# The next sequence's in-projection and convolutions inside the last head group of a decoder layer

### What does this kernel compute?

```python
x = x + mamba(layernorm(x))
x = x + attention(layernorm(x), ctx)      # causal, 16 heads of 16, plus cross-attention
x = x + moe(layernorm(x))                 # starts with a layernorm of its own

def mamba(h):
    x, z = split(in_proj_w @ h.T)                     # 512 channels each
    x = silu(conv4(x) + conv_b)                       # depthwise, 4 taps, causal
    dt_in, B, C = split(x_proj_w @ x)                 # 64, 16, 16 rows
    delta = softplus(dt_w @ dt_in + dt_b)
    h_t = exp(delta * A) * h_{t-1} + delta * B * x    # 16 states for each channel
    return out_proj_w @ ((sum_n C * h_t + D * x) * silu(z))

def moe(x):
    xn = layernorm(x) * gamma + beta
    abel = gelu(xn @ abel_w + abel_b)
    w = softmax(top2(xn @ gate_w + gate_b))           # 2 of 8 experts
    m = sum_e w_e * (gelu(xn @ ew1[e] + eb1[e]) @ ew2[e] + eb2[e])
    m = m @ expm(g0) @ expm(g1) @ expm(g2)
    gate = sigmoid(concat(abel, m) @ gc_w + gc_b)
    return x + abel * (1 - gate) + m * gate
```

### Which lines change?

- The next sequence's first norm, its transposes, the x half of its in-projection and the four convolutions move from `entry` into the last head group of `attend`. TensorE runs the transposes in step 4 and one or two products in each of steps 5 to 10. VectorE copies the products to SBUF (ScalarE did so before) and convolves them.
- From the second step of the last group on, in every attention, the ring of score banks has five banks and not three.
- In `entry`, TensorE runs the x-projection ahead of the projection of the heads. The gate half of the in-projection runs behind the logits, and ScalarE's gate Silus behind the Gelu.
- The two norms of the third part share one Newton chain for both inverse roots: the second variance is taken as v2 = var + EPS * (var + EPS), and the scale of the second norm is the product of the two roots and of var + EPS.
- The copy of the routing weights goes from VectorE to ScalarE, and the dot products of the Abel branch with the gate vector into the expert stage.

The first sequence keeps its order, but for the split of the product loop. Declarations, the placing of tiles and all but the head of longer removed stretches are left out:

```diff
@@ -459,6 +460,17 @@
+        def convolve(dve, link, src, dst, m):
+            dve.wait_ge(S["xp_ready"], m + 1)
+            link(nc.vector.tensor_scalar(dst[:, m, :], src[:, m, 0:T], conv_w[:, m, 0:1], conv_b[:, m:m + 1],
+                                         ALU.mult, ALU.add))
+            for j in range(1, DCONV):
+                ins = nc.vector.scalar_tensor_tensor(dst[:, m, :], src[:, m, j:j + T], conv_w[:, m, j:j + 1],
+                                                     dst[:, m, :], ALU.mult, ALU.add)
+                if j < DCONV - 1:
+                    link(ins)
+            ins.then_inc(S["xc_ready"], 1)
@@ -701,8 +713,12 @@
                     link(nc.vector.tensor_tensor(rest, rest, part[:, :, 0:DM], ALU.add))
-                    if b == 0:
-                        link(nc.vector.tensor_scalar(ab_all[:, :, DM], abel_gate[:], gcb[:, 0:1], -1.0, ALU.add, ALU.mult))
+                    told = abel_gate[:, TT * b:TT * (b + 1)]
+                    for t in range(TT):
+                        link(nc.vector.tensor_tensor_reduce(out=turn_out, in0=part[:, t, 0:DM], in1=gcw[:, 0:DM],
+                                                            scale=1.0, scalar=0.0, op0=ALU.mult, op1=ALU.add,
+                                                            accum_out=told[:, t:t + 1]))
+                    link(nc.vector.tensor_scalar(part[:, :, DM], told, gcb[:, 0:1], -1.0, ALU.add, ALU.mult))
                     nc.vector.tensor_tensor(part, part, bias_all[:, TT * b:TT * (b + 1), :], ALU.subtract)\
@@ -775,6 +791,7 @@
             begins, ends = b < NB, b >= 1
+            GATE_BANKS = (7, 1, 2, 3) if ends else (1, 2, 3, 4)
@@ -815,7 +832,7 @@
                     if begins:
-                        pool.wait_ge(S["bc3_ready"], 2)
+                        pool.wait_ge(S["fxT_mm"], 2)
                     pool.wait_ge(S["fxn_ready"], TT)
@@ -920,33 +937,49 @@
                     pe.wait_ge(load_w, 16 * len(FIRST))
-                if begins:
-                    to_columns(pe, xnE, TT * ends, 0)
+                def gates_in():
                     if ends:
-                        spread_sums()
-                    pe.wait_ge(S["xT_ready"], 2 + 2 * ends)
...
+                        pe.wait_ge(S["abel_pre"], TT)
+                    for m in range(DT):
+                        if not ends:
+                            pe.wait_ge(S["xp_ready"], m + 1)
                         for k in range(KM):
-                            last = mm(bank((2 + m) % 5), in_w[:, k, m * P:(m + 1) * P], xT[:, k, :],
+                            last = mm(bank(GATE_BANKS[m]), in_w[:, k, (DT + m) * P:(DT + m + 1) * P], xT[:, k, :],
                                       k == 0, k == KM - 1)
                         last.then_inc(S["inproj_mm"], 1)
-                if begins:
+                def steps_in():
                     pe.wait_ge(S["xp_ready"], DT)
...
+                if b == 0:
+                    to_columns(pe, xnE, 0, 0)
+                    pe.wait_ge(S["xT_ready"], 2)
+                    for m in range(DT):
+                        for k in range(KM):
+                            last = mm(bank((2 + m) % 5), in_w[:, k, m * P:(m + 1) * P], xT[:, k, :],
+                                      k == 0, k == KM - 1)
+                        last.then_inc(S["inproj_mm"], 1)
+                    gates_in()
+                    steps_in()
+                elif begins:
+                    spread_sums()
+                    steps_in()
+                    project()
+                if begins:
                     pe.wait_ge(S["dtin_ready"], 1)
                     for m in range(DT):
-                        pe.wait_ge(S["z_ready"], m + 1)
+                        if b == 0:
+                            pe.wait_ge(S["z_ready"], m + 1)
                         mm(bank(1 + m), dt_w[:, m * P:(m + 1) * P], dtin[:], True, True).then_inc(S["dt_mm"], 1)
...
                     abel()
+                if begins and ends:
+                    gates_in()
                 if not begins:
@@ -977,30 +1010,42 @@
                     bias(range(8))
-                if begins:
-                    act.wait_ge(S["xT_mm"], 2 + 2 * ends)
+                def inputs_in(m):
+                    act.wait_ge(S["xc_ready"], m + 1)
+                    nc.scalar.activation(xs[:, m, :], xc[:, m, :] if b == 0 else xs[:, m, :], ACT.Silu)\
+                        .then_inc(S["xs_ready"], 1)
+                def gates_out(m):
+                    act.wait_ge(S["inproj_mm"], DT + m + 1)
+                    nc.scalar.activation(zs[:, m, :], bank(GATE_BANKS[m]), ACT.Silu).then_inc(S["z_ready"], 1)
+                def rows_out():
+                    act.wait_ge(S["xdbl_mm"], 1)
+                    nc.scalar.activation(dtin[:], bank(0)[0:RK], ACT.Copy).then_inc(S["dtin_ready"], 1)
+                    nc.scalar.activation(b_src[:], bank(0)[RK:RK + NS], ACT.Copy).then_inc(S["b_src_ready"], 1)
+                    nc.scalar.activation(bc3[0:2 * NS], bank(0)[RK:RK + 2 * NS], ACT.Copy).then_inc(S["bc_hi"], 1)
+                if b == 0:
+                    act.wait_ge(S["xT_mm"], 2)
                     nc.scalar.activation(xT[:, 0, :], bank(0), ACT.Copy).then_inc(S["xT_ready"], 1)
...
                     for m in range(DT):
-                        act.wait_ge(S["xc_ready"], m + 1)
-                        nc.scalar.activation(xs[:, m, :], xc[:, m, :], ACT.Silu).then_inc(S["xs_ready"], 1)
...
+                        inputs_in(m)
+                        gates_out(m)
+                    act.wait_ge(load_w, 16 * len(FIRST))
+                    act.wait_ge(id_ready, 2)
+                    for m in range(DT):
+                        nc.scalar.activation(D_wide[:, m, :], ident[:], ACT.Copy, scale=D_skip[:, m:m + 1])
+                    nc.scalar.activation(table_at[:], dt_b[:, 0:1], ACT.Exp)
+                    rows_out()
+                elif begins:
+                    for m in range(DT):
+                        inputs_in(m)
+                    rows_out()
                     nc.scalar.activation(table_at[:], dt_b[:, 0:1], ACT.Exp)
                 if begins:
-                    act.wait_ge(S["xdbl_mm"], 1)
-                    nc.scalar.activation(dtin[:], bank(0)[0:RK], ACT.Copy).then_inc(S["dtin_ready"], 1)
...
@@ -1022,9 +1067,15 @@
                     nc.scalar.activation(ab[:, :, 0:DM], ab[:, :, 0:DM], ACT.Gelu).then_inc(S["abel_ready"], 1)
-                if begins:
+                    if begins:
+                        for m in range(DT):
+                            gates_out(m)
+                        nc.scalar.activation(table_at[:], dt_b[:, 0:1], ACT.Exp)
+                    act.wait_ge(S["wT_mm"], 1)
+                    nc.scalar.activation(selT[:], bank(6)[0:NE], ACT.Copy).then_inc(S["wT_ready"], 1)
+                if b == 0:
                     link(nc.scalar.activation(table_at[:], dt_b[:, 0:1], ACT.Exp))
-                else:
+                elif not begins:
                     bias(range(NQ - TT, NQ))
@@ -1044,48 +1095,31 @@
-                def norm_first():
+                def norms():
                     for t in range(TT):
...
                     fed(ins)
-                    fed(nc.vector.tensor_scalar(fvar[:, 0, :], fmv[:, :, 1], EPS, None, ALU.add))
-                    inverse_root(fed, fvar[:, 0, :], froot[:, 0])
+                    v, w = fvar[:, 0, :], fvar[:, 1, :]
+                    fed(nc.vector.tensor_scalar(v, fmv[:, :, 1], EPS, None, ALU.add))
+                    fed(nc.vector.scalar_tensor_tensor(w, v, EPS, fmv[:, :, 1], ALU.mult, ALU.add))
+                    inverse_root(fed, fvar[:], froot[:])
                     for t in range(TT):
-                        nc.vector.tensor_scalar(xnF[:, t, :], x1[:, t, :], fmv[:, t, 0:1], froot[:, 0, 1, t:t + 1],
+                        nc.vector.tensor_scalar(xnF[:, t, :], x1[:, t, :], fmv[:, t, 0:1], froot[:, 1, 0, t:t + 1],
                                                 ALU.subtract, ALU.mult).then_inc(S["fxn_ready"], 1)
-
-                def norm_second():
...
+                    fed(nc.vector.tensor_tensor(fscale[:], v, froot[:, 1, 0, :], ALU.mult))
+                    fed(nc.vector.tensor_tensor(fscale[:], fscale[:], froot[:, 1, 1, :], ALU.mult))
                     dve.wait_ge(S["fxn_ready"], TT)
                     for t in range(TT):
-                        nc.vector.tensor_scalar(xn2[:, 0, t, 0:DM], xnF[:, t, :], froot[:, 1, 1, t:t + 1], None,
+                        nc.vector.tensor_scalar(xn2[:, 0, t, 0:DM], xnF[:, t, :], fscale[:, t:t + 1], None,
                                                 ALU.mult).then_inc(S["fxn_ready"], 1)
...
-
-                def conv(m):
...
@@ -1144,13 +1178,6 @@
                     fed(nc.vector.tensor_tensor(base[:], base[:], counted[:, TT, :], ALU.add))
-                    dve.wait_ge(S["wT_mm"], 1)
-                    nc.vector.tensor_copy(selT[:], bank(6)[0:NE]).then_inc(S["wT_ready"], 1)
...
```

(112 more changed lines are left out.)

6 lines of the change are left out of this document (removed).

### What does the profiler show before the change?

How to read it: one execution, slowest core, us unless ns; L and a number is a source line. 1 busy time by engine, 2 the same in 40 slices (tenths; PEclk the granted TensorE clock), 3 DMA queues, 4 the chain that set the end, 5 groups by cost and what they waited for, 6 DMA issues and landing times. The chain is left out here.

```text
span 1775.6 us, 19509 instructions
## 1 busy us (share of the span) xinstructions
PE 1464.0 (82%) x6552; PEld 720.0 (41%) x6552; DVE 1274.5 (72%) x2013; ACT 820.6 (46%) x1590; POOL 645.1 (36%) x630
## 2 busy tenths in 40 slices
PE   5697889995998799878988899946687998499895
PEld 2354422242554222244543232422242224388784
DVE  5998588748995888389986886699958872443324
ACT  3643336756453367664434467443333674222121
POOL 2565332303864413108643232057643131212220
PEclk9899979997999899998998899989997998599998
DMA  4950452003002531021005420030044202257744
GB/s 119 343 170 1 116 131 59 15 12 135 16 1 70 141 73 35 14 96 56 1 22 137 89 59 26 10 129 7 0 116 107 59 15 85 74 168 248 237 131 142
DMA packets 128068, 153.87 MB, mean 87 GB/s; under 512 B 19109, under 2 KB 107694, under 8 KB 125920
## 3 DMA queue, kind: packets, MB, share of 16 engines
q1 hardware_dynamic: 124224, 143.96, 28.0%
q0 software_dynamic: 3744, 8.66, 1.3%
HBM read 102.82 MB, written 50.99 MB: 87 GB/s over the span
## 5 line engine op out<-in xcount | busy, mean ns | idle before, releaser
L171 PE MATMUL PS<-arena 128*32 128x512 f32 (+10 forms) x4150 | 833.1, 450 | 78.0 <-DVE maxs L1865 21.8
L171 PEld LDWEIGHTS PS<-arena 128*32 128x32 f32 (+3 forms) x4150 | 364.3, 128 | 522.0 <-ACT arena L1833 205.2
L1833 ACT ACTIVATE arena<-PS 128x512 f32<-128x512 f32 (+3 forms) x768 | 362.1, 550 | 251.7 <-PE PS L171 250.7
L1415 POOL TENSOR_TENSOR arena<-arena 128x1024 f32<-128x1024 f32 x124 | 292.7, 2362 | 204.8 <-DVE arena L1438 106.5
L1861 DVE TENSOR_REDUCE maxs<-PS 128x1 f32<-128x1024 f32 x256 | 298.2, 1215 | 44.1 <-PE PS L171 44.0
L1438 DVE TENSOR_TENSOR_SCAN arena<-PS,arena 128x1024 f32<-128x1024 f32 x128 | 292.2, 2283 | 0.2
L1387 ACT ACTIVATE PS<-arena,A_neg 128x511 f32<-128x511 f32 x256 | 166.3, 682 | 189.0 <-DVE arena L1438 188.8
L171 PE MATMUL PS<-arena,ident 128*128 128x512 f32 (+1 forms) x560 | 248.7, 569 | 5.4 <-DVE arena L1447 5.4
L1575 POOL TENSOR_SCALAR_AFFINE_SELECT arena<-arena 128x128 f32<-128x128 f32 x256 | 72.6, 296 | 262.4 <-ACT arena L1833 257.9
L1447 DVE TENSOR_TENSOR arena<-arena,PS 128x1024 f32<-128x1024 f32 x128 | 156.2, 1221 | 6.8 <-PE PS L171 2.5
L171 PEld LDWEIGHTS PS<-arena,ident 128*128 128x128 f32 x560 | 106.1, 193 | 88.9 <-issue 72.2
(11 more groups left out here) (266 smaller groups left out, 1576.6 us busy)
## 6 DMA issues: line engine op xcount, KB each, us to landing
arena<-in_ew SPq DMA_DIRECT2D x46, 512.0 KB
arena<-stack_parts SPq DMA_DIRECT2D x288, 64.0 KB, 2.3
rows_in<-nil SPq DMA_DIRECT2D x16, 1088.0 KB, 12.6
arena<-b_rows SPq DMA_DIRECT2D x16, 1024.0 KB, 8.1
stack_parts<-arena SPq DMA_DIRECT2D x40, 384.0 KB, 2.8
arena<-stack_parts SPq DMA_DIRECT2D x96, 128.0 KB, 4.3
arena<-rows_in SPq DMA_DIRECT2D x23, 272.0 KB, 5.3
xn<-dens SPq DMA_DIRECT2D x24, 256.0 KB
```

The costliest lines, as they stand in the source:

```text
L171: return nc.tensor.matmul(o, l, r, start=start, stop=stop)
L1415: nc.gpsimd.tensor_tensor(b_sb[i % 2], u[:, 2 * kh:2 * kh + 2, :], Brow[:, n, :].unsqueeze(1).to_broadcast([P, 2, T]), ALU.mult).then_inc( ...
L1833: nc.scalar.activation(probs[(HG * s + h) % NPR][:, 0:N], ring_bank(n)[:, 0:N], ACT.Exp, scale=HD ** -0.5).then_inc(S["ring_read"], 1)
```

### How fast was the old version?

| | |
|---|---|
| time, median of 3 runs | 1783.05 us (1777.03 to 1783.68) |
| the profiled execution: its time, its span | 1777.37 us, 1775.6 us |
| PE busy (TensorE matmul) | 1464.0 us, 82% |
| DVE busy (VectorE) | 1274.5 us, 72% |
| ACT busy (ScalarE) | 820.6 us, 46% |
| POOL busy (GpSimd) | 645.1 us, 36% |
| PE in 376 to 400 us, 410 to 420, 420 to 430 | 23.75 us of 24, 4.63 us of 10, 1.60 us of 10 |
| PE, DVE and ACT in 350 to 376 us | 21.55, 6.00 and 19.63 us of 26 |

### What was predicted before the run?

Exps just set the last group's pace; a 58.3 us serial stage follows three attentions. 13 us saved less 5 plus 0.5 nets 8.5 at three boundaries, 25.5; with the last attention, 31 of 1783: 1752 us, between 1739 and 1769.

### Did it help?

| | before | after |
|---|---|---|
| time, median | 1780.04 us (1776.77 to 1783.68, 4 runs) | 1748.38 us (1748.14 to 1749.74, 4 runs) |
| span of the profiled execution | 1775.6 us | 1746.4 us |
| mean granted clock of TensorE | 0.934 | 0.937 |

A forecast was written before the change was run, and what follows sets the result against it.

The forecast's parts named there:

- The stage was forecast 13 us shorter: Serial stage from the copy of the last sums to the first scan, 58.3 us: 13 us come out of it.
- the end of the projection of the heads: In the serial stage: the projection waits only for the x-projection and ends some 3 us earlier.
- the 2.5 us to be saved behind the columns: Of 22.5 us behind the gamma and beta columns, 2.5 go as dots and routing-weight copy leave VectorE.
- The forecast's own sum for the columns: In the stage: three terms take the gamma and beta columns from 409.57 to about 399, 10.5 us earlier.
- The moved products were to cost 5 us: Last head group: steps become TensorE-bound, 3.0 us with one product, 3.9 with two, against 2.46; plus 5 us over six steps.
- 0.5 from the ring: Last head group with moved products: the ring of five returns about 0.5 us of their 5 us.
- 3 us from the ring: Last attention, which takes no products: the wider ring gives about 3 us.
- 3 us from the joined norms and moved dots: At the last attention: the joined norms and moved dots give 3 us more.
- The second root: In the stage, from 401.6 to 404.50: VectorE loses the second root, 2.9 us.
- the forecast 31 us: Whole kernel: 25.5 us from three boundaries and the gains at the last attention, together 31 us of 1783.
- The feared stall: Last head group: products wait behind VectorE and stall the Exps, 4 us or more a step; gate Silus hold up the first decay.
- The 1795 us: Whole kernel: the time at which it ends if the products and Exps stall; chance of slower 0.02.

### Why the prediction held in its total and missed in its terms

**The main cause.** The kernel became faster because the serial stage between the last head group of one sequence and the first scan of the next became shorter, at three boundaries, from 57.0 us to 47.6, 46.8 and 46.7: 30.0 us in all. Two things paid for it or added to it: the products that moved out lengthened three last groups from 26.44 to 29.78 us (10.0 us in all), and the last attention's group and the closing stage gave 4.15 and 4.1 us. With 0.9 us from elsewhere that is the 29 us between the two profiled executions (1775.6 and 1746.4 us).

In the first of these stages the gamma and beta columns came 8.6 us earlier, counted from the copy of the last sums. The projection of the heads ended 0.8 us earlier. VectorE's chain from there to the second normalised tiles, without the fourth convolution and the second root, became 5.2 us shorter (11.0 to 5.9). And TensorE took up the columns' transposes 0.5 us behind the start of those tiles and not 3.9, since the step-size products were no longer in its way: 3.4 us, of which slower transposes took back 0.8.

**Which part of the change it was.** Undoing the move of the x half and its convolutions (with the order of the two projections that goes with it) brought the kernel from 1748.4 to 1762.1 us: the stage grew by 10.9 us and each last group shrank by 7.5. Splitting the joined root again brought it to 1762.6 us, keeping the ring at three banks to 1760.4 us. These are worth 14, 14 and 12 us as the last part added, more than 29 in sum. Some 5, 2 and 3 us of that lie in parts whose code is the same; in the last groups and the stages it is 10, 12 and 9 us. The parts also depend on each other: with the x half back in it the stage took 57.9 us, no less than the 57.0 before, though the second root and the gate half were out of its way. The traces show two ways. TensorE's half clock takes a different toll in each order of the work. And a path that is cut short pays only while no other is longer: in the kernel before, the tiles of the second norm were ready 2.8 us before TensorE reached them, so a shorter root alone would have moved the columns by nothing (an estimate, not tried). The ring alone, put into the kernel before, gave only 7 us (1769.9 against 1776.6 us; 3 to 10 by the interval), though its groups were 16.6 us shorter. The ring does not do it alone, and the other two were not tried alone. The gate half behind the logits, the copy on ScalarE and the moved dots were not tried one by one.

**The stage was forecast 13 us shorter and became 10.0 us shorter.** This is the step that missed. The term that failed is the end of the projection of the heads, put 3 us earlier, and 0.8 us earlier as measured; with it failed the 2.5 us to be saved behind the columns, of which 0.6 came. The forecast took the durations of TensorE's products from the kernel before, where the granted clock in this stage was 1.00 until the routing. After the change TensorE worked at 1.2 GHz for much of two places, around a wait of 1.18 us in the sums and behind one of 2.75 us ahead of the columns' transposes: the two sets of sums took 6.58 us (2.94 and 3.64) where they had taken 3.97, the columns' transposes 1.89 for 1.09, and the routing began 6.4 us behind the end of the columns and not 4.8. That is 5.0 us in the first stage.

That it is the clock was shown by giving TensorE five more matmuls in those waits, with results nobody reads: the kernel took 1740.3 us, 8 us less, and its stages were 12.7, 14.2 and 14.4 us shorter than before. At the second and third boundary, where sums, transposes and logits all ran at 1.00, the projection ended 3.4 us earlier and the part behind the columns was 2.2 and 2.4 us shorter. With the clock held the forecast 13 us is there. Why the clock fell is shown only in part: matmuls in the waits brought it back, but at the first boundary the first sums were slow already ahead of the 1.18 us wait.

The forecast's own sum for the columns does not come out either. Its three terms (3 us for the projection, 2.9 for the fourth convolution, 2.9 for the second root) make 8.8 us and not 10.5. The 1.7 us left over have no source in it; the runs show in their place TensorE's order of work, 3.4 us less waiting behind the step-size products.

The Trainium skill, TensorE: Matmul & The Clock Gate, under "What's actually happening", puts it that "the default state is throttled, and activity releases the throttle"; this case agrees: around the columns and the logits the granted clock was 1.00 with the added matmuls (401 to 408 us) and 0.66 without them (400 to 410 us).

**The moved products were to cost 5 us in each of three groups less 0.5 from the ring, and cost 3.34 net.** The mechanism was right: steps with products are bound by TensorE, 2.83 us with one and 3.69 with two, forecast 3.0 and 3.9, and they were as long with three banks as with five. The products cost 31.44 - 26.43 = 5.0 us with three banks, as forecast, but that is in part luck: by the step lengths the six steps that were priced account for 3.9 us of it (an estimate: two steps at 3.69 and four at 2.83, against 2.46), and the rest lies in earlier steps of the group. The term that was mis-sized is the ring, which returned 1.66 us and not 0.5, in the steps that carry no products.

**The last attention was to gain 3 us from the ring and 3 us from the joined norms and moved dots.** It gained 4.15 and 4.1. A step of pure attention ran at the pace of its Exps, 22.29 us for the group where it had been 26.44.

**The second root is on the path once the rest is changed.** It was forecast as 2.9 us taken off the path. Put back alone in the changed kernel it cost 2.8 us in the mean of three stages (1.7 to 3.8) and 3.3 in the last: 2.4 of instructions, the rest mostly a longer stretch at half clock behind a longer wait. In the kernel before, where TensorE reached the tiles 2.8 us after they were ready, it cost nothing at the columns.

**The total is near by luck: the errors offset each other.** The stages fell 3 us short three times, 9 us; the groups were 1.2 us cheaper three times, the last attention 2.3 us better, and about 1 us came from elsewhere. That brings the forecast 31 us to 29.

**The feared stall did not come.** It was that the moved products would wait behind VectorE's copies and convolutions and hold up the Exps by 4 us a step, and that the gate Silus would hold up the first decay. At the first boundary the copies and convolutions kept up: the products waited once, 0.56 us, for the copied columns. The gate Silus ended 5 us ahead of the routing's last step, and the first scan waited 0.23 us for the decay. The 1795 us that went with this fear do not follow from its price either: 4 us in each of six steps of three groups are 72 us, and not the 43 us between 1752 and 1795.

**Is the move worth anything but clock?** This stays open. With the idle time filled in both, the kernel with the x half in the stage took 1750.9 us and the one with it in the group 1740.3: 11.4 us less in the stage against 7.5 us more in the group, at each boundary. But in the former GpSimd's addition held VectorE up 2.0 us ahead of the columns at every boundary, and the logits behind that wait ran at half clock for part of their time and took 1.3 to 1.7 us longer. Taken off by estimate, the stage is about 51 us and the difference 8 us, hardly more than the 7.5 us that the group pays. So the move is worth 14 us in the kernels as they stand, and it is not shown to be worth more than a microsecond or two where neither the half clock nor this collision occurs. A kernel without the collision was not tried.

### What carries over to other kernels?

Work moved out of a serial stage into a nearly full one is worth the difference: here some 8 us of TensorE cost 7.5 us in a group that could have run at the pace of ScalarE's Exps, and gave 10.9 in the stage, much of it through the clock. Before a term is counted, see which engine ends last at the place where it should pay: a shorter chain of VectorE gives nothing while TensorE is still busy with earlier work. Durations read off the kernel before hold only as long as the granted clock does: taking work out of a stage leaves TensorE waiting, so look at the clock wherever its work gets thinner, and price the products behind such a wait at both levels. Where TensorE waits a microsecond or three on a path that it bounds next, idle-time matmuls into a free bank can pay; fifteen of them took 8 us off here.

### What did the runs show of the hardware?

- A change in the last head group changed the clock in the stage behind it. The ring alone changed nothing in the stage's code, but that stage took 58.1, 63.8 and 58.1 us instead of 57.0, with clocks down to 0.50 in stretches that had 1.00 before. Why is not shown.
- A VectorE instruction with four elements a partition took 2.33 us beside a GpSimd addition. Timeline of the kernel after, VectorE, then GpSimd:

```profile
1485.94 0.15 DVE L1112 TENSOR_TENSOR fscale<-fvar,froot 128x4 f32<-128x4 f32 x1
1486.13 2.33 DVE L1113 TENSOR_TENSOR fscale<-fscale,froot 128x4 f32<-128x4 f32 x1
```
```profile
1486.11 2.34 POOL L837 TENSOR_TENSOR x<-x,arena 128x1024 f32<-128x1024 f32 x1 [28.65 <-DVE arena L1110]
```

The same instruction takes 0.16 us at the other boundaries. GpSimd had started 0.02 us earlier, and VectorE ended with it. The Trainium skill, SBUF — State Buffer, under "Who interferes with whom", says that a VectorE instruction with two SBUF inputs contends with a GpSimd instruction that reads SBUF; this case agrees, with 2.33 against 0.16 us and with 2.73 against 0.68. VectorE's four additions of the step-size bias, whose large input comes from PSUM, kept their speed beside GpSimd's addition of 402.58: 2.72 us from 403.26, as in the kernel before.
